# A layer of convolution attention and ternary feed-forward: first tiles reordered, weight quantising split between GpSimd and ScalarE

### What is the reference?

```python
xn = _layernorm(x)                                   # x: (4, 8192, 1024) f32
# attention branch
a, g = split(xn @ W1 + b1, 2);  y = a * sigmoid(g)   # W1: 1024 x 2048
y = depthwise_conv(y, softmax(conv_shared_weight))   # 15 taps, 16 heads
attn = y @ W2 + b2
# feed-forward branch
def weight_quant(w):
    scale = 1.0 / clip(mean(abs(w)), 1e-5)
    return clip(round(w * scale), -1, 1) / scale
def act_quant(x):                                    # per row
    scale = 127.0 / clip(max(abs(x)), 1e-5)
    return clip(round(x * scale), -128, 127) / scale
h = act_quant(xn) @ weight_quant(w1).T               # 1024 -> 4096
h = silu(depthwise_conv1d(h, conv_w) + conv_b)       # 3 taps along the sequence
ffn = act_quant(h) @ weight_quant(w2).T              # 4096 -> 1024
return x + attn + ffn
```

### What was edited?

Quantising: GpSimd clips each piece, still f32, at plus or minus the mean, up to two pieces ahead of ScalarE. ScalarE then multiplies by 2^-9 over the mean in one instruction that writes fp8; its rounding gives -2^-9, 0 or 2^-9. The factor 2^9 goes into the conv taps and into the output scale. VectorE no longer takes part in it.

First tiles: the bias arrives laid out as a block of 128 x 514 and is split on the chip by five VectorE operations, with no small transfers behind it; the casts of W1 and W2, the normalisation of tiles 0 to 5 (its maximum now a function of its own, `ln_q`) and the loads stand in another order.

```diff
+CLIP_AHEAD = 2
+TERN = 2.0 ** -9
+def clip_units(p):
+    done = sum(qu_step(t) for t in range(QU_FROM, p)) + CLIP_AHEAD * (p > QU_FROM)
+    upto = min(NU, sum(qu_step(t) for t in range(QU_FROM, p + 1)) + CLIP_AHEAD)
+    return [("qu", u) for u in range(done, upto)] if QU_FROM <= p < NT else []
...
     def sp(e):
...
-        e.wait_ge(p_set, 4)
-        e.dma_start(out=scr_n[120:128, :], in_=zrow[0:8, :]).then_inc(d_z, 16)
         e.wait_ge(v_f, 1)
         e.dma_start(out=scr_T.rearrange("(t c) -> t c", t=128), in_=Zs).then_inc(d_t1, 16)
         sp_x(e, 4)
+        e.wait_ge(p_set, 3)
+        e.dma_start(out=scr_n[120:128, :], in_=zrow[0:8, :]).then_inc(d_z, 16)
         sp_n(e, 0)
+        sp_n(e, 1)
+        sp_x(e, 5)
         for kc in range(4):
             w2_load(e, kc)
-        sp_n(e, 1)
+        sp_n(e, 2)
+        sp_x(e, 6)
...
-        sp_x(e, 5)
         for kc in range(4, KC):
             w2_load(e, kc)
...
+    def pool_clip(e, u):
+        n = qu_load(u)
+        buf = slot_buf(load_slot(n))
+        if u == 0:
+            e.wait_ge(v_qs, 1)
+        e.wait_ge(d_bg[load_slot(n)], 16 * load_count(n))
+        i = u // 32
+        e.tensor_scalar(buf, buf, qsc[:, i:i + 1], qsc[:, 4 + i:5 + i], Alu.min, Alu.max).then_inc(p_cl, 1)
...
     def pool(e):
...
+        for kc in range(4):
+            pool_w2(e, kc)
         for p in range(3, NT):
+            if p + 2 < NT and p < 5:
+                pool_xb(e, p + 2)
+            if p == 3:
+                for kc in range(4, KC):
+                    pool_w2(e, kc)
+            if p == QU_FROM:
+                for _, u in clip_units(p):
+                    pool_clip(e, u)
             if p + 3 < NT:
                 pool_rstd(e, p + 3)
-            if p + 2 < NT:
+            if p + 2 < NT and p >= 5:
                 pool_xb(e, p + 2)
-            if p in (3, 4):
-                for kc in range(4 * (p - 3), 4 * (p - 2)):
-                    pool_w2(e, kc)
+            if p > QU_FROM:
+                for _, u in clip_units(p):
+                    pool_clip(e, u)
...
     def act_bg(e, kind, u):
...
-        e.activation(buf, buf, Act.Copy, bias=MAGIC, scale=qsc[:, 2 + u // 32:3 + u // 32]).then_inc(a_t, 1)
-        if u:
-            act_bg_fin(e, u - 1)
-
-    def act_bg_fin(e, u):
         buf = slot_buf(load_slot(qu_load(u)))
-        e.wait_ge(v_cl, u + 1)
+        e.wait_ge(p_cl, u + 1)
+        if u >= 4:
+            e.wait_ge(a_q, u - 1)
...
-        e.activation(dst, buf, Act.Copy, bias=-MAGIC, saturate=False).then_inc(a_q, 1)
+        e.activation(dst, buf, Act.Copy, scale=qsc[:, 2 + u // 32:3 + u // 32], saturate=False).then_inc(a_q, 1)
...
-    def dve_clip(e, kind, u):
-        if kind == "mu":
-            return
-        buf = slot_buf(load_slot(qu_load(u)))
-        e.wait_ge(a_t, u + 1)
-        e.tensor_scalar(buf, buf, MAGIC + 1.0, MAGIC - 1.0, Alu.min, Alu.max).then_inc(v_cl, 1)
```

### Where does the old version spend its time?

The page is one execution under the profiler, slowest core; times in us unless marked ns, Lnnn a source line. Parts: engine busy times, 40 slices in busy tenths (PEclk is TensorE's granted clock), DMA queues, the critical chain, the costliest instruction groups (busy, mean ns, idle before and its releaser), DMA issues.

```text
span 1429.5 us, 29109 instructions; the slowest of 8 cores (1416.6 to 1429.5 us)
## 1 busy us (share of the span) xinstructions
PE 1322.8 (93%) x9134; PEld 805.4 (56%) x9183; DVE 1058.2 (74%) x1992; ACT 830.3 (58%) x1215; POOL 493.8 (35%) x546
## 2 busy tenths in 40 slices
PE   3859998998898877999999999999999999999998
PEld 1324443444444455666666666666666666666653
DVE  6455655787776478778888887888888888878874
ACT  3327665488878665555555555555555555555540
POOL 5352322323321003253343333432433433425335
PEclk9879999999999999999999999999999999999999
DMA  9958999336974411122321431322223213312323
GB/s 277 322 192 258 318 317 294 141 104 221 308 241 163 141 52 25 45 61 68 82 61 46 91 75 45 68 74 69 61 55 95 61 46 86 79 46 60 75 60 88
DMA packets 86710, 177.63 MB, mean 124 GB/s; under 512 B 41592, under 2 KB 41736, under 8 KB 86560
## 3 DMA queue, kind: packets, MB, share of 16 engines
q1 hardware_dynamic: 63376, 96.88, 21.1%
q10 hardware_dynamic: 18368, 61.53, 14.1%
q0 software_dynamic: 4816, 17.37, 7.6%
HBM read 124.02 MB, written 42.81 MB: 117 GB/s over the span
## 4 chain that ended last, share of the span: by engine, by line
PE 66%; DMA 12%; issue 7%; DVE 5%; ACT 5%; POOL 3%; SPq 2%; ACTq 1%; DVEq 0%; POOLq 0%
PE bk L625 29%; PE bk L643 15%; PE bk L645 8%; PE bT L645 7%; DMA q<-fw2t 5%; DMA q<-fw1t 3%; DMA xr<-xin 2%; SPq L335 2%; DMA stg<-fw2t 1%; PE bk L550 1%; PE bk L608 1%; PE bk L609 1%; PE bk L548 1%; DMA scr_T<-stg 1%; ACT q L784 1%
## 5 line engine op out<-in xcount | busy, mean ns | idle before, releaser
L625 PE MATMUL bk<-nTw,q 128*128 128x258 bf16 x4096 | 496.5, 273 | 17.5 <-DVE y L1090 16.9
L815 ACT ACTIVATE tapA<-bk,cb_c,cw_c 128x256 f32<-128x256 f32 x512 | 286.9, 562 | 360.1 <-PE bk L625 329.5
L625 PEld LDWEIGHTS bk<-nTw,q 128*128 128x128 fp8e4 x4096 | 398.7, 98 | 119.1 <-issue 26.1
L643 PE MATMUL bk<-q,n2T 128*128 128x512 fp8e4 x1024 | 388.1, 379 | 1.7 <-DVE n2T L1140 1.6
L1083 DVE SCALAR_TENSOR_TENSOR tapA<-bk,cw_c,tapA 128x256 f32<-128x256 f32 x512 | 241.4, 480 | 158.1 <-ACT tapA L815 156.7
L509 POOL TENSOR_TENSOR qt<-h2a,s2b 128x1024 f32<-128x1024 f32 x64 | 158.4, 2480 | 370.6 <-ACT s2b L926 192.3
L509 POOL TENSOR_TENSOR qt<-h2b,s2b 128x1024 f32<-128x1024 f32 x64 | 158.4, 2486 | 254.0 <-DVE n2T L1140 159.7
L1090 DVE SCALAR_TENSOR_TENSOR y<-bk,cw_c,tapA 128x256 f32<-128x256 f32 x512 | 221.9, 474 | 0.1
L550 PE MATMUL bk<-W1s,xnT 128*128 128x512 bf16 x512 | 197.9, 386 | 5.1 <-issue 4.7
L645 PE MATMUL bk<-q,n2T 128*128 128x512 fp8e4 x512 | 194.0, 379 | 0.0
L645 PE MATMUL bT<-q,n2T 128*128 128x512 fp8e4 x512 | 194.0, 379 | 0.0
(11 more groups left out here) (110 smaller groups left out, 1439.9 us busy)
## 6 DMA issues: line engine op xcount, KB each, us to landing
stg<-fw2t ACTq DMA_DIRECT2D x40, 512.0 KB, 7.5
xr<-xin SPq DMA_DIRECT2D x33, 512.0 KB, 12.0
scr_r<-rt SPq DMA_DIRECT2D x32, 512.0 KB, 4.6
ro<-scr_r SPq DMA_DIRECT2D x32, 512.0 KB, 3.9
ro<-xin POOLq DMA_DIRECT2D x32, 512.0 KB, 5.7
out<-ro SPq DMA_DIRECT2D x32, 512.0 KB, 2.7
q<-fw1t ACTq DMA_DIRECT2D x31, 512.0 KB, 13.5
q<-fw2t ACTq DMA_DIRECT2D x24, 512.0 KB, 15.6
```

The source lines that it names most:

```text
L625: i = e.matmul(bank[:, 0:258], q1[:, kc * HID + hc * 128:kc * HID + (hc + 1) * 128], nTw[:, o:o + 258], start=(kc == 0), stop=(kc == KC - 1))
L643: e.matmul(b0[:, 0:512], lhs, q2[:, hc * D:hc * D + 512], start=(hc == 0), stop=(hc == HC - 1))
L815: e.activation(tapA[:, (k % 4) * WIN:(k % 4 + 1) * WIN], bank[:, 1:1 + WIN], Act.Identity, bias=cbc[:, hc:hc + 1], scale=cwc[:, hc * 3 + 1 ...
```

### How long did it take before?

| what | before |
|---|---|
| time, median of 3 runs | 1429.78 us (1428.87 to 1431.79) |
| the profiled execution | 1431.08 us; span 1429.5 us on the slowest core |
| busy in the span | TensorE 1322.8, VectorE 1058.2, ScalarE 830.3, GpSimd 493.8 us |
| 70 to 80 us | TensorE 0.31 us busy of 10, granted clock 0.67, DMA share 0.67 |
| 80 to 100 us | TensorE 14.25 us busy of 20, granted clock 0.64 and 0.83 |
| 150 to 200 us | TensorE 45.81 of 50, DMA share 1.00 (318 GB/s) |
| 275 to 400 us | TensorE 115.95 of 125, VectorE 95.39, ScalarE 102.15, GpSimd 38.52 |
| load of x tile 5 in the chain of waits | from 46.80 us, 27.18 us long |
| GpSimd, one tile's work in the quantising stage | 306.70 to 312.76 us, the next tile's from 320.03 us |

### What was expected?

TensorE was taken to bound most of the program: 1429.8 - 11 (waits at the start) - 9 (wait for gate products) + 1 (late pieces) = about 1411 us, between 1401 and 1422 in 8 of 10 cases.

### Did it help?

Change in run time: -1.7%.

The changed kernel takes 1406.0 to 1406.6 us where the kernel before took 1430.8 us (median of four runs, two runs of the changed kernel in which one die ran at a lower granted clock left out): ratio 0.9829, 95% interval 0.9809 to 0.9848, about 24 us. The profiled execution took 1406.35 us, with a span of 1404.8 us on its slowest core.

What follows compares the result with a forecast made beforehand.

Steps and rivals of the forecast that it cites:

- two waits of TensorE: First tiles: 12.04 us for a normalised copy and 3.34 us for a W2 cast; 11 us of the 15.38 to be gained.
- the first wait ends with the 27 us load of x tile 5: First tiles: TensorE's 12.04 us wait lasts until tile 5's load, queued behind W2 and the first weight pieces, lands.
- casts W2 earlier: First tiles: GpSimd casts W2 earlier, against TensorE's 3.34 us wait; counted within the 11 us from both waits.
- 9 us forecast: Quantising stage, 275 to 500 us: about 9 of TensorE's 11.3 us wait for VectorE's gate products comes off the end.
- room on ScalarE and VectorE: Quantising stage: ScalarE freed of 73 us and VectorE of 44 us, so both can answer TensorE in time.
- The rival: Quantising: a 2480 ns GpSimd clip overloads it by over 3 us in each of 15 tiles; near 1455 us; slower overall 0.08.
- the 1038 ns assumed: Quantising: a GpSimd clip costs about its same-size cast, 1038 ns, about 4.4 us a tile.
- GpSimd still fits: Quantising: clips of about 4.4 us beside some 6 us of other GpSimd work fit a tile of some 13.3 us.
- The 1 us given back: Sums of magnitudes: weight pieces that land late there add 1 us to the forecast time.

### Why was the prediction right, and where its reason was wrong?

The forecast was 1411 us, 1401 to 1422; the kernel takes about 1406 us, ratio 0.9829 (0.9809 to 0.9848). The change gains in two places, and in both an engine that works through a fixed list reaches sooner what TensorE needs next. At the start VectorE no longer stands at tile 6's load with tile 5 in need, and GpSimd casts W2 earlier: by the start of tile 7 the mean over the cores is 11.3 us earlier (106.7 against 118.0 us). In the quantising stage ScalarE spends one step of 1.15 us on a weight piece (128 x 1024) where two took 2.20 us: the stretch from tile 18 to the feed-forward stage takes 208.3 us instead of 218.3. With the old quantising on the new start it takes 218.6 us, and the program 0.9939 of the time before.

**The start: size right, cause wrong.** The prediction took 11 us from two waits of TensorE, for a normalised copy and for a W2 cast, because tile 5 would be loaded ahead of W2 and W2 cast earlier. From tile 4 to tile 7 these waits did fall, from 13.0 to 1.2 us in the mean over the cores. But with the loads of tile 5, tile 6 and W2 in the old order the kernel lost nothing (0.9828; tile 7 at 107.1 us). The step that failed is "the first wait ends with the 27 us load of x tile 5": that load is tile 6's. Tile 5 had landed and its statistics were done at 64 us; VectorE stood 9.15 us at the statistics of tile 6, which its list had ahead of tile 5's normalisation. With the old loads and that order both put back, VectorE stands 6.96 us there and tile 7 comes 4.1 us later than with the old loads alone. So the right size was in part luck: the change also reordered VectorE's list, which the prediction did not name. Whether the earlier loads would have done with the old list was not run.

**The other half of the start is GpSimd's list**, which the prediction named ("casts W2 earlier") and from which it expected the smaller part, at most the 3.34 us of TensorE's wait. With the casts put later that wait was 4.32 us, and tile 6 came 3.6 us later, tile 7 3.8 us. The two orders, undone one at a time, give 7.9 of the 11.3 us back. The rest was not undone by itself; in the trace before, GpSimd works some 4.6 us on the small operations for tile 6's standard deviation ahead of tile 5's copy, which the change turns round. Tile 3 starts 5.3 us earlier, but tile 4 does not (63.6 against 62.9 us): its transpose now waits 4.8 us in the mean for its copy, where it waited 0.1. So nothing that was won up to tile 3 lasts, whatever part the bias without small transfers has in it.

**The quantising: 9 us forecast, 10.0 measured, and the closeness is luck.** The prediction counted 9 of the 11.3 us that TensorE waited for the gate products, which VectorE makes from ScalarE's gates. That wait fell only to 6.6 us on the slowest core, from 11.2 to 7.6 us in the mean over the cores. The other 6.4 us are terms that it did not count: TensorE's wait for VectorE's sums of the attention output (2.5 to 0.2 us), 1.3 us of other idle time, and 2.8 us less for the same products (201.3 to 198.5 us busy), beside a mean granted clock of 0.99 instead of 0.98.

The reason given, room on ScalarE and VectorE, is half of it. In the stage ScalarE was freed of 58 us in the mean where 73 were forecast, VectorE of 21 where 44 were. With the clips on VectorE, two pieces ahead, ScalarE has its short step and VectorE is no less loaded than before: while no load was waited for (tiles 18 to 25) this took 88.0 us, against 92.7 with the old quantising and 90.0 with the clips on GpSimd. There ScalarE's time makes the gain, and VectorE's freed time was not needed. But only 2.8 of the 10.0 us are won in those tiles. Behind them VectorE stood 22 us at loads, TensorE waited up to 11.0 us for one gate product, and the program took 0.9929; how much VectorE's freed time counts there is not shown. That ScalarE's time counts in both parts is: doubling its step cost 10.9 us up to tile 25 and 19.3 us behind it, and took the whole to 1.0050. GpSimd's part is to stand at the loads (15.7 us in the changed kernel) with a list that holds no gate; the delay still reaches ScalarE, which waits 48 us for its clips.

**The rival**, a clip at 2480 ns that would end near 1455 us, fell: the clip takes 1.18 us alone and 1.3 to 1.4 in the mean, above the 1038 ns assumed, and GpSimd still fits (136.7 us busy of 208.3 in the mean). The Trainium skill, "GPSIMD Engine Reference", section "Elementwise — side-by-side cycle accounting", puts the cost of a two-input operation to its two reads, which take turns at the read port; the trace agrees in kind, with 2480 ns for the multiply of two tensors and 1.18 us for the clip of one.

**The 1 us given back** for late pieces during the sums of magnitudes was not seen: from tile 7 to tile 18 it took 142.1 us, against 144.0 before, within what the runs differ.

### What carries over to other kernels?

When an engine's wait ends with a load, count through its list to see whose load it is: the tile in need may have landed long ago, with a later tile's first operation standing ahead of it. Before moving a step to another engine, ask which engine can stand at a load without holding what the bottleneck needs next: here the same clips, two pieces ahead, made the quantising stage 14 us longer on VectorE than on GpSimd, though each is cheaper on VectorE. That a wait shrinks does not say that the time shrinks by it: count the other waits and the bottleneck's own busy time as well. Adding work to an engine to test its share can slow a second engine, so prefer taking work away or moving it.

### What did the runs show of the hardware?

VectorE's two scalings of a tile (f32, 128 x 1024) slow down beside GpSimd's clips, and the clips beside them. The first took 750 ns in the quantising stage before and 1308 ns in the mean after, the clips 1.18 us alone and up to 1.63 us. Before (VectorE's groups by form, 262 to 440 us):

```profile
L1010 DVE TENSOR_SCALAR xn<-xn,lnc 128x1024 f32<-128x1024 f32 x14 | 10.5, 750 | 4.4 <-POOL xnb L448 4.4
```

Core 2 of the changed kernel, VectorE's timeline:

```profile
330.28 1.62 DVE L1020 TENSOR_SCALAR xn<-xn,lnc 128x1024 f32<-128x1024 f32 x1 [1.16 <-POOL xnb L457]
332.07 1.43 DVE L1024 TENSOR_SCALAR nbf<-xn,lnc 128x1024 bf16<-128x1024 f32 x1 [0.18 <-DVE xn L1020]
```

and GpSimd's four clips, which follow without a gap:

```profile
330.16 1.19 POOL L475 TENSOR_SCALAR stg<-stg,qsc 128x1024 f32<-128x1024 f32 x1
331.33 1.63 POOL L475 TENSOR_SCALAR stg<-stg,qsc 128x1024 f32<-128x1024 f32 x1
332.94 1.62 POOL L475 TENSOR_SCALAR stg<-stg,qsc 128x1024 f32<-128x1024 f32 x1
334.55 1.18 POOL L475 TENSOR_SCALAR stg<-stg,qsc 128x1024 f32<-128x1024 f32 x1
```

The two engines take turns. The first clip keeps its 1.19 us though VectorE's operation starts 0.12 us into it, and that operation ends 0.55 us behind it. The second clip, lengthened, ends 1.06 us behind VectorE's operation; the second VectorE operation ends 0.54 us behind that clip, and the third clip 1.06 us behind that. A shared rate would have lengthened the first clip too. The Trainium skill, "SBUF — State Buffer", section "SBUF: two separate sides", says that the port pair these two engines share is an exclusive lock, held for the whole instruction, against a VectorE operation in a two-port mode or with two inputs in SBUF; the trace agrees to within 0.2 us (0.55 of VectorE's 0.75 us, and 1.06 of a clip's 1.18 us, lie behind the other's end), but does not show the mode.

It is the main reason why VectorE's busy time in the stage fell by only 21 us in the mean with 44 us of clips gone: on core 2 the two scalings took 69.5 us in the whole program instead of 51.3. The extra work on VectorE, which cost 20 us in the stage, lengthened the clips to 1.6 to 1.7 us, and ScalarE waited 77 us for them in the mean instead of 50; how much of that is the longer clips and how much VectorE's own 44 us was not separated.
